# LoRA A matrices read as contiguous weight tiles, A_down's hi part beside its lo part, and the 64-row rest of F as one 128-row tile

### Which function is being tuned?

```python
def lora_add(base, inp, A, B):
    Ab = A[layer_idx][lora_indices]
    Bb = B[layer_idx][lora_indices]
    t = jnp.einsum('bri,bni->bnr', Ab, inp)
    return base + jnp.einsum('bor,bnr->bno', Bb, t) * SCALE
gate = lora_add(jnp.einsum('bnh,fh->bnf', x, W_gate), x, A_gate, B_gate)
up = lora_add(jnp.einsum('bnh,fh->bnf', x, W_up), x, A_up, B_up)
act = jax.nn.silu(gate) * up
down = lora_add(jnp.einsum('bnf,hf->bnh', act, W_down), act, A_down, B_down)
...
x = x + down
...
w_eff = w_q + lora_delta
x = x + x @ w_eff.T
```

### What was edited?

The A units' hi and lo parts are written with the tiles contiguous: ScalarE and VectorE read the raw unit with a stride, and TensorE reads the weight tile without one. For A_down a weight tile of 128 columns holds the hi parts of four adapters (64 columns) beside their lo parts, and is used for the 256 tokens of these adapters, once with act hi and once with act lo. One tile of A_down so takes four matmuls of 256 columns where it took three of 512, and the products lo with lo are added too. VectorE then adds the lower 64 rows of t to the upper ones before it masks 64 rows instead of 128. The last 64 rows of W_down and A_down are given twice, so that act hi (rows 0 to 63) over act lo (rows 64 to 127) is one 128-row tile: two matmuls in place of three. On ScalarE and VectorE the loop over the two halves of the down units is unrolled, one of the five passes over the gate and up units stands behind its loop, and the last group's feed-forward part stands outside the loop.

```diff
-        act_lo = sb("act_lo", [P, FT, TG], F32R)
+        act_lo = sb("act_lo", [P, NT, TG], F32R)
...
+        def by_tile(w, slot):
+            return w[:, slot, :].rearrange("p (k c) -> p k c", k=KT)
+
+        def is_ad(at):
+            return U_AD <= at < U_D
+
+        NARROW = P // 2
+
+        def ad_parts(c):
+
+            raw = raw_by_tile(c, False)
+            for h, w in enumerate((w_hi, w_lo)):
+                tiles = by_tile(w, c % SLOTS)
+                yield tiles[:, :, 0:NARROW], tiles[:, :, NARROW:P], raw[:, :, h * NARROW:(h + 1) * NARROW]
+
+        def raw_by_tile(c, last):
+
+            raw, at = w_raw[:, c % 2, :], c if last else c % U_FFN
+            if U_A <= at < U_UP0 or is_ad(at):
+                return raw.rearrange("p (c k) -> p k c", k=KT)
+            return raw.rearrange("p (k c) -> p k c", k=KT)
...
-            def round_unit(c, half):
+            def round_unit(c, half, last=False):
 
                 act.wait_ge(w_loaded[c % 2], 16 * (half + (c // 2 + 1 + MORE_LOADS)))
-                copy(w_hi[:, c % SLOTS, :], w_raw[:, c % 2, :]).then_inc(w_rounded, 1)
+                if is_ad(c):
+                    for hi, _, raw in ad_parts(c):
+                        done = copy(hi, raw)
+                else:
+                    done = copy(by_tile(w_hi, c % SLOTS), raw_by_tile(c, last))
+                done.then_inc(w_rounded, 1)
...
+                copy(t_rounded[0:rows_in, :], t_masked[0:rows_in, :]).then_inc(t_rounded_s, 1)
                 act.wait_ge(t_rounded_s, n + 1)
-                parts = [(c, m, p) for c in range(2) for m in range(2) for p in range(2)]
+                parts = [(c, m, p) for c in range(2) for m in range(sets) for p in range(2)]
...
+                if is_ad(c):
+                    for hi, lo, raw in ad_parts(c):
+                        done = nc.vector.tensor_tensor(lo, raw, f32(hi), ALU.subtract)
+                else:
+                    done = nc.vector.tensor_tensor(by_tile(w_lo, c % SLOTS), raw_by_tile(c, last),
+                                                   f32(by_tile(w_hi, c % SLOTS)), ALU.subtract)
+                done.then_inc(w_split, 1)
...
+                rows, under = slice(0, NARROW), slice(NARROW, P)
+                nc.vector.tensor_copy(t_masked[rows, :], t_ps[under, :]).then_inc(t_summed, 1)
+                dve.wait_ge(t_summed, 2 * g + 1)
+                nc.vector.tensor_tensor(t_masked[rows, :], t_masked[rows, :], t_ps[rows, :], ALU.add).then_inc(t_summed, 1)
+                dve.wait_ge(t_summed, 2 * g + 2)
+                nc.vector.tensor_tensor(by_half(t_masked[rows, :]), by_half(t_masked[rows, :]), masks(rows),
+                                        ALU.mult).then_inc(t_masked_s, 1)
+                place_t(2 * g + 1, rows, 1, lambda m, p: t_d[LO, :, :].rearrange("r (s p) n -> r s p n", s=2)[:, :, p, :])
...
-                with loop(dve, 5) as i:
+                def pairs(i, at):
...
+                with loop(dve, 4) as i:
+                    pairs(i, 0)
+                pairs(4, 4)
...
-                nc.vector.tensor_tensor(act_lo[0:FREST, NT, :], gated[0:FREST, 1, :],
+                nc.vector.tensor_tensor(act_hi[FREST:P, NT, :], gated[0:FREST, 1, :],
...
-                with loop(dve, 2) as it:
+                for it in range(2):
...
-            with loop(dve, NG) as g:
-                ffn(g)
+            with loop(dve, NG - 1) as g:
+                ffn(g, False)
+            ffn(NG - 1, True)
...
+            def stacked(out_ap, slot, k, stop=False):
+
+                cols = slice(k * P, (k + 1) * P)
+                mm(out_ap, w_hi[:, slot, cols], act_hi[:, NT, :], start=False, stop=False)
+                return mm(out_ap, w_lo[:, slot, cols], act_hi[:, NT, :], start=False, stop=stop)
...
-                        last = three(t_ps[:, cols], w_hi[:, U_A + s, k::KT], w_lo[:, U_A + s, k::KT],
+                        tile = slice(k * P, (k + 1) * P)
+                        last = three(t_ps[:, cols], w_hi[:, U_A + s, tile], w_lo[:, U_A + s, tile],
                                      x_hi[:, k, cols], x_lo[:, k, cols], k == 0, k == KT - 1)
...
-                        last = three(t_ps[:, :], w_hi[0:n, c % SLOTS, k::KT], w_lo[0:n, c % SLOTS, k::KT], m_hi, m_lo,
-                                     t == 0, t == FT - 1)
+                        tile = slice(k * P, (k + 1) * P)
+                        for h, w in enumerate((w_hi, w_lo)):
+                            cols = slice(h * TG // 2, (h + 1) * TG // 2)
+                            for i, m in enumerate(act_moving(t) if t < NT else (act_hi[:, t, :],)):
+                                last = mm(t_ps[:, cols], w[:, c % SLOTS, tile], m[:, cols], start=t == h == i == 0,
+                                          stop=t == NT, skip_group_check=True)
...
-                                    tiles=min(KT, FT - s * KT))
+                                    tiles=min(KT, NT - s * KT))
                         if s == 2:
+                            last = stacked(out_ps[jj % 2][:, :], c % SLOTS, NT - s * KT)
...
+    def rest_twice(a):
+        return np.concatenate([a, a[..., whole:]], -1)
+
+    down = padded(rest_twice(w_down), 1, FP).reshape(HT, P, FC, KT, P).transpose(0, 2, 4, 3, 1)
...
-    ad = padded(a_down, 2, FP).reshape(NADAPT, RANK, FC, KT, P).transpose(0, 2, 4, 1, 3)
+    ad = padded(rest_twice(a_down), 2, FP).reshape(NADAPT, RANK, FC, KT, P).transpose(0, 2, 4, 1, 3)
```

More of the change, by code:

```diff
@@ L68, in build @@
 def build(nc, x_in, idx_in, code_in, w_in, agu_in, bgu_in, ad_in, bd_in, qw_in, slog_in, qa_in, qb_in,
-          mask_gu_in, mask_d_in, out):
+          mask_gu_in, out):
     ctx = ExitStack()
@@ L107, in build @@
         mask_gu = sb("mask_gu", [P, BG // 2])
-        mask_d = sb("mask_d", [P, BG])
         gated = sb("gated", [P, 2, TG])
@@ L168, in build @@
         t_masked_s, t_rounded_s, t_rest_s = sem("t_masked_s"), sem("t_rounded_s"), sem("t_rest_s")
+        t_summed = sem("t_summed")
         t_hi_placed, t_lo_placed = sem("t_hi_placed"), sem("t_lo_placed")
@@ L374, in _ @@
             pool.dma_start(mask_gu[:, :], mask_gu_in).then_inc(masks_loaded, 16)
-            pool.dma_start(mask_d[:, :], mask_d_in).then_inc(masks_loaded, 16)
             wait(slog_loaded, 16)
@@ L504, in round_b, with place_t @@
                 copy(b_stack[:, :, 0:width], b_raw[:, :, 0:width]).then_inc(b_rounded, 1)
-            def place_t(n, both_sets, dst):
+            def place_t(n, rows_in, sets, dst):
                 act.wait_ge(t_masked_s, n + 1)
-                copy(t_rounded[:, :], t_masked[:, :]).then_inc(t_rounded_s, 1)
+                copy(t_rounded[0:rows_in, :], t_masked[0:rows_in, :]).then_inc(t_rounded_s, 1)
                 act.wait_ge(t_rounded_s, n + 1)
-                parts = [(c, m, p) for c in range(2) for m in range(2) for p in range(2)]
+                parts = [(c, m, p) for c in range(2) for m in range(sets) for p in range(2)]
                 for c, m, p in parts:
                     rows = slice(32 * (2 * m + p), 32 * (2 * m + p) + 32)
-                    last = copy(dst(slice(32 * c, 32 * c + 32), m, p), f32(t_source(rows, both_sets, m, p)))
+                    source = t_rounded[rows, :].rearrange("r (s p n) -> r s p n", s=2, p=2)[:, :, p, :]
+                    last = copy(dst(slice(32 * c, 32 * c + 32), m, p), f32(source))
                 last.then_inc(t_hi_placed, 1)
[L518 to L521, removed]
             def gu_dst(rows, m, p):
@@ L526, in d_dst @@
             def d_dst(rows, m, p):
-                return t_d[rows, 2 * m + p, :]
+                return t_d[rows, :, :].rearrange("r (s p) n -> r s p n", s=2)[:, :, p, :]
             def silu_pair(q, k):
@@ L546, in _, with ffn @@
                 round_unit(c, 0)
-            def ffn(g):
+            def ffn(g, last):
                 base, half = g * U_FFN, g * (U_FFN // 2)
@@ L557, in ffn @@
                 done(2)
-                place_t(2 * g, True, gu_dst)
+                place_t(2 * g, P, 2, gu_dst)
                 round_unit(5, half)
@@ L565, in ffn @@
                 round_unit(7, half)
-                with loop(act, 5) as i:
+                def pairs(i, at):
                     for k in range(8):
@@ L574, in ffn @@
                             round_act(g * FT + q, 1 + k // 2, act_hi[:, bass.ds(q, 1), :])
-                        round_unit(8 + k, half + i * 4)
+                        round_unit(8 + at * 8 + k, half + (i - at) * 4)
+                with loop(act, 4) as i:
+                    pairs(i, 0)
+                pairs(4, 4)
                 done(44)
@@ L586, in ffn @@
                 done(47)
-                place_t(2 * g + 1, False, d_dst)
+                place_t(2 * g + 1, NARROW, 1, d_dst)
                 round_unit(51, half)
-                with loop(act, 2) as it:
+                for it in range(2):
                     for k in range(12):
@@ L598, in ffn @@
```

(80 more changed lines are left out.)

### What did one profiled run look like?

How to read it: one execution, slowest core, us unless ns; L and a number is a source line. 1 busy time by engine, 2 the same in 40 slices (tenths; PEclk the granted TensorE clock), 3 DMA queues, 4 the chain that set the end, 5 groups by cost and what they waited for, 6 DMA issues and landing times.

```text
span 1875.2 us, 28589 instructions
## 1 busy us (share of the span) xinstructions
PE 1848.1 (99%) x8352; PEld 1528.0 (81%) x8352; DVE 1458.3 (78%) x2871; ACT 604.7 (32%) x761; POOL 143.4 (8%) x269
## 2 busy tenths in 40 slices
PE   6999999999999999999999999999999999999998
PEld 5888888778888888778888888778888888787886
DVE  4888886886888885886888886886888886885653
ACT  4333333224333333224333333224333333222330
POOL 4000000010000000010000000000000000001010
PEclk8999999999999999999999999999999999999999
DMA  7555543444555544444555444444444444445652
GB/s 227 185 156 167 159 131 127 159 152 125 184 164 168 152 140 129 146 158 145 168 167 163 144 130 148 142 154 147 140 147 139 131 135 148 144 137 178 196 181 82
DMA packets 157060, 285.60 MB, mean 152 GB/s; under 512 B 16930, under 2 KB 97970, under 8 KB 156514
## 3 DMA queue, kind: packets, MB, share of 16 engines
q1 hardware_dynamic: 143906, 248.56, 41.7%
q0 software_dynamic: 13120, 36.71, 6.8%
HBM read 264.17 MB, written 44.11 MB: 164 GB/s over the span
## 4 chain that ended last, share of the span: by engine, by line
PE 96%; SPq 1%; issue 1%; DMA 1%; DVE 1%; ACT 0%; DVEq 0%; POOL 0%; ACTq 0%; POOLq 0%
PE out_ps L928 12%; PE out_ps L930 11%; PE out_ps L929 11%; PE gate_ps L928 9%; PE gate_ps L930 9%; PE up_ps L928 8%; PE gate_ps L929 8%; PE up_ps L930 8%; PE up_ps L929 8%; PE gate_ps L952 2%; PE t_ps L928 2%; PE up_ps L952 2%; PE t_ps L929 2%; PE t_ps L930 2%; PE t_ps L962 1%; PE out_ps L952 1%
## 5 line engine op out<-in xcount | busy, mean ns | idle before, releaser
L490 ACT ACTIVATE w_hi<-w_raw 128x1024 fp32r<-128x1024 f32 x320 | 336.8, 1053 | 496.1 <-PE gate_ps L952 216.5
L647 DVE TENSOR_TENSOR w_lo<-w_raw,w_hi 128x1024 fp32r<-128x1024 f32 x320 | 390.7, 1222 | 116.0 <-ACT w_hi L490 108.4
L744 DVE COPY_PREDICATED room<-q_mask,code_ps 128x256 f32<-128x256 uint8 (+1 forms) x840 | 361.8, 479 | 2.9
L928 PE MATMUL gate_ps<-x_hi,w_hi 128*128 128x512 f32 x704 | 282.1, 401 | 8.9 <-DVE x_lo L653 8.9
L928 PE MATMUL out_ps<-act_hi,w_hi 128*128 128x512 f32 x704 | 280.7, 399 | 0.0
L930 PE MATMUL gate_ps<-x_hi,w_lo 128*128 128x512 f32 x704 | 276.7, 393 | 0.0
L929 PE MATMUL gate_ps<-x_lo,w_hi 128*128 128x512 f32 x704 | 275.2, 391 | 0.0
L930 PE MATMUL out_ps<-act_hi,w_lo 128*128 128x512 f32 x704 | 274.6, 390 | 0.0
L929 PE MATMUL out_ps<-act_lo,w_hi 128*128 128x512 f32 x704 | 274.1, 389 | 0.0
L738 DVE TENSOR_SCALAR q_mask<-room,thr 128x256 uint8<-128x256 f32 (+1 forms) x840 | 272.0, 364 | 0.7
L928 PE MATMUL up_ps<-x_hi,w_hi 128*128 128x512 f32 x672 | 268.3, 399 | 0.0
(11 more groups left out here) (118 smaller groups left out, 2113.4 us busy)
## 6 DMA issues: line engine op xcount, KB each, us to landing
w_raw<-w_in SPq DMA_DIRECT2D x268, 512.0 KB, 3.5
b_raw<-bgu_gathered SPq DMA_DIRECT2D x264, 128.0 KB, 2.5
w_raw<-weff_scratch SPq DMA_DIRECT2D x32, 512.0 KB, 4.3
bgu_gathered<-bgu_in SPq DMA_DIRECT2D x32, 352.0 KB
x_scratch<-x POOLq DMA_DIRECT2D x32, 256.0 KB, 2.4
out<-x POOLq DMA_DIRECT2D x32, 256.0 KB, 2.7
ad_gathered<-ad_in SPq DMA_DIRECT2D x32, 192.0 KB
w_raw<-ad_gathered SPq DMA_DIRECT2D x12, 512.0 KB, 3.2
```

The source lines that it names most:

```text
L490: return nc.scalar.activation(dst, src, ACT.Copy)
L647: nc.vector.tensor_tensor(w_lo[:, c % SLOTS, :], w_raw[:, c % 2, :], f32(w_hi[:, c % SLOTS, :]), ALU.subtract).then_inc(w_split, 1)
L744: add(lambda: nc.vector.copy_predicated(target, q_mask[:, 2 * (i % 3) + chain, 0:width], code_of.to_broadcast([P, width])), after=0, befor ...
L928: mm(out_ap, w_hi_ap, m_hi, start=start, stop=False)
```

### How long did it take before?

| quantity | value |
|---|---|
| time, median of 3 runs | 1876.96 us (1876.0 to 1877.15) |
| span of the profiled execution | 1875.2 us |
| TensorE busy | 1848.1 us, 99%, 8352 matmuls |
| VectorE busy | 1458.3 us, 78% |
| ScalarE busy | 604.7 us, 32% |
| share of TensorE in the chain that ended last | 96% |
| mean DMA rate | 152 GB/s |

### Faster or slower?

The edit saved 2.8% of the run time.

The changed kernel takes 1824.45 us (median of 4 runs, 1822.76 to 1827.89) against 1876.74 us before in the same comparison: ratio 0.9724, 95% interval 0.9712 to 0.9735, so 2.8% faster. The profiled executions have spans of 1875.2 and 1822.3 us, 52.9 us apart.

A forecast was written before the change was run, and what follows sets the result against it. TensorE, 99% busy, was taken to bound the kernel, so matmul paces sum: 24, 17 and 13 us make 54 us off, less 1 to 2 us for late t_gu, giving 1824 us, range 1811 to 1842.

The forecast's parts named there:

- A_down: A_down on TensorE: 86 new matmuls at 0.12 us take about 10.7 us, 6.0 us less in each of four groups, 24 us.
- A_gate and A_up: A_gate and A_up on TensorE: 48 matmuls at 0.12 us save 5.8 us a group, in three groups, 17 us.
- The last 64 rows of F as one 128-row tile: End of each third down unit: 1.21 us falls to about 0.8, 0.4 us times 32, 13 us.
- Late t_gu and x_lo: Later groups: t_gu a little late since A finishes sooner after ScalarE's and VectorE's gate-unit work; 1 to 2 us taken back.
- The rival, strided reads and unrolled code that make weights late in every down unit: Slower VectorE makes weights 0.7 us late in 96 down units: 67 us, about 1890 us; chance of slower 0.03.

### Why was the prediction right?

The kernel went from 1876.7 to 1824.5 us, 52.3 us less; 1824 us was forecast, as a sum of shorter TensorE stages. The main cause is the pace of TensorE's matmuls in the stages of the LoRA A matrices: with weight tiles read contiguously a matmul of 256 columns starts every 0.12 us, while with a stride of eight elements the step is 0.24 to 0.25 us whether it has 256 or 512 columns. With the stride alone put back, the rest of the change kept, the kernel took 1869.6 us.

**A_down, forecast 24 us, measured 25.0.** The forecast took 0.12 us for 256 contiguous columns, as an estimate between the 0.106 us of 128 columns and half of the 0.22 us of 512. That is what the trace shows (two successive ones start at 1505.21 and 1505.33 us). The two parts of the change need each other: 86 matmuls of 256 columns with the stride took 20.78 us a group, contiguous matmuls of 512 columns 14.83, and contiguous ones of 256 columns 10.4, where the kernel before took 16.7. The Trainium skill, in "Advanced Engine Details and Errata", section "SBUF Cachelines", speaks of cachelines of 16 bytes, has a penalty for each access that goes to another one and wants at least two hits on one; by that, float32 values eight elements (32 bytes) apart would pay at each element. The traces agree in direction: the load of a weight tile takes 337 ns with the stride and 192 without. No run here varies the stride to show where the penalty begins.

**A_gate and A_up, forecast 17 us in three groups and nothing in the first, measured 17.0 and 0.3.** In the first group t_gu is ready when loads and the set-up let it be, as forecast: ScalarE's last steps ahead of it wait for DMAs in both kernels.

**The last 64 rows of F as one 128-row tile, two matmuls in place of three, forecast 13 us, measured 20.7.** This is the gain that was mis-sized. The forecast took one matmul and one of two changes of the row count off the end of each third down unit, 0.4 us of 1.21, and left the other change, from 128 to 96 rows at LoRA, as costly. There is no such cost: LoRA starts 0.23 us after the last 128-row matmul, like any other, so that the stretch fell to 0.68 us. LoRA itself, which the sum left as it was, became 0.1 us shorter. With the 64-row tile put back in the down units the kernel took 1844.9 us, 0.64 us per third unit more; with three matmuls of 128 rows it took 1832.4 us, 0.23 us per unit more. So 0.41 us of the 0.64 was the 64-row shape, over 32 units 13 us, and the matmul left out is worth 7 us.

**Late t_gu and x_lo, forecast 1 to 2 us, measured 13.5.** This is the other mis-sized term, and it hid the first. t_gu is t of A_gate and A_up as LoRA reads it, x_lo the lo part of the next group's x. The forecast had that A_gate and A_up, which now end sooner, hide less of VectorE's and ScalarE's work; the two delays that cost most were not in its sum. One is the strided reading of the raw A units, which moved the stride from TensorE to ScalarE and VectorE: 2.22 and 2.12 us instead of 1.06 and 1.23. x_lo comes about 1 us late in three groups, 3.8 us in all; with the units read and written in their raw order the wait is gone and the gate unit takes 5.54 us again. The other is a gap of 2.8 us on VectorE behind the jump back to the start of the group loop. t_gu then is late by 2.8 us in the second and third group, TensorE idles and runs its next matmuls 0.43 us apart, at a granted clock of 0.50, the lower of its two levels (1.2 GHz), which makes 4.3 us each. With VectorE's group loop written out both waits are gone, though the whole time stayed within the noise (1822.2 us), since gaps at other places took back 5.6 us. The gap comes with the unrolled loops, not with the new layout: the kernel before has it too once it gets those loops, but there 11.4 us of A_gate and A_up hide it. In the changed kernel they take 5.75 us and no longer do. The changed kernel with the old loops was not run. About 1.1 us of the 13.5 is neither: 0.4 us in each of the three groups, which is there without the gap too and is of the size forecast; what it is was not separated.

The Trainium skill, in "Runtime: NRT & Kernel Launch", section "Instruction fetch mechanics", says that a taken branch to a target outside the window of two pages has to wait for the page to be fetched. The gap behind the jump agrees with it, and so does the number of packets in the queue of instructions, 28 before and 52 after; but no run shows the fetch itself, so that the cause of the gap is argued and not shown. Its advice to unroll fully is borne out in part only: the written-out loop lost the gap at the jump and had gaps of 2.28 and 3.91 us at places without a jump.

**The quantized layer, not in the forecast, measured 3.3 us less.** Before the change VectorE left its group loop right ahead of this layer, with a gap of 3.38 us, and TensorE waited 2.10 us for it. With the last group outside the loop the gap is gone. The kernel before with the new loops alone took 1873.4 us against 1877.3, and its last stage 175.16 us instead of 178.30.

**The rival, strided reads and unrolled code that make weights late in every down unit, about 1890 us.** Its mechanism is real, since both do slow VectorE and ScalarE, but in the later groups it made TensorE wait at five places (three times for x_lo, twice for t_gu) and not in 96 down units: down took 123.9 us a group with the change where it took 129.1, and VectorE at 81% busy kept up.

The total came out within 1 us of the forecast because a gain 8 us larger at the 128-row rest, 1 us more in A_down and 3 us not foreseen in the quantized layer stood against 12 us more of waits. The forecast of the paces was right; that of the total was in part luck.

### What carries over to other kernels?

Where weight tiles are read with a stride, first look at the step between matmuls for two widths: if 256 columns take as long as 512, the columns do not set the pace (here the strided weight tile did), and narrower matmuls pay only once the layout is contiguous. A stage that becomes short stops hiding what ran beside it, so read the side engines' gaps at that place (here 2.8 us behind a loop's jump, which cost 4.3 us on TensorE) before taking the whole gain. A tile with fewer rows can cost more than its matmuls (here 0.41 us more than the same matmuls with 128 rows): putting the hi and lo parts of a half tile over each other saved one matmul and a shape that cost more than it.

### What did the runs show of the hardware?

- A strided weight tile (float32r, eight elements apart) takes 337 ns to load against 192, and the step between matmuls is 0.24 to 0.25 us at 256 and at 512 columns; contiguous, the steps are 0.12 and 0.227 us.
- A tile of 64 rows between 128-row and 96-row ones costs 0.41 us more than 128-row matmuls in its place; going from 128 to 96 rows costs nothing that can be seen.
- VectorE stands still for 1.4 to 3.9 us at some places with nothing in the view that it waits for, or with a releaser that it does not need: 2.8 us behind the jump of a long loop body (0.33 us behind the same jump in the kernel before), 3.38 us where it left the loop in the kernel before, and 1.35 to 3.91 us in straight code. Which of them appears differed from one version of the code to the next; why is open.
